# Sixteen graphs through four graph layers on one core: a new order of all five engine queues, and a rebuilt prologue

### Which function is being tuned?

```python
x = ln(x + L0(x, adj))   # 8-head attention under a mask, Wo, norm, feed-forward 128-512-128, norm
x = ln(x + L1(x, adj))   # graph attention: softmax(leaky_relu(el + er) where adj > 0) @ h
x = ln(x + L2(x, adj))   # sum over r = 1..4 of (adj == r) @ x @ weight[r], plus bias
x = ln(x + L3(x, adj))   # two convolutions: elu(x @ root + (adj == 1).T @ x / degree @ rel + b)
```

### What was edited?

Four things change together. (1) All lists of pieces are new, the steady ones too; no steady piece is added or removed. (2) The prologue loads the columns first, then the first weights with the identity, then the first graph; the other weights and the row constants come behind the first pack. The first graph's three projections use three PSUM banks (C_bank and both B banks) instead of one after another in C_bank. ScalarE runs one exponential at the start. Products of weights and constants that every engine waited for before its list began are formed inside the lists. (3) The bounce in DRAM is laid out by head, with the doubled parts written twice, so that a pack is one transfer to 64 partitions for the queries and one for the keys instead of four and four to 16 partitions each. (4) A helper for dummy matmuls is added; its counts are all zero.

```diff
+BUSY = {}
+WARM_UP = (0, 0, 0)
+HI_PARTS, LO_PARTS = ((0, 1), (0, 2)), ((2, 3), (1, 3))
...
 PE_ORDER = order("""
-    attn.V.4@1 attn.V.5@1 attn.V.6@1 mid.V.7 attn.S.0 attn.S.1 late.agg.0 late.agg.1 mid.turn_ctx.0 late.agg.2
-    attn.S.2 attn.S.3 attn.S.4 late.agg.3 mid.turn_back.0 late.rel.0 attn.S.5 mid.wo.0 late.agg.4 late.agg.5 attn.S.6
-    attn.S.7 attn.S.8 late.rel.1 next.proj.0 late.agg.6 late.agg.7 attn.S.9 attn.S.10 late.rel.2 mid.turn_z.0
...
+    attn.S.0 attn.S.1 attn.S.2 late.agg.0 late.agg.1 mid.turn_ctx.0 attn.S.3 late.agg.2 late.agg.3 mid.turn_back.0
+    late.rel.0 attn.S.4 attn.S.5 mid.wo.0 late.agg.4 attn.S.6 late.agg.5 attn.S.7 attn.S.8 late.rel.1 late.agg.6
+    attn.S.9 late.agg.7 next.proj.0 attn.S.10 attn.S.11 attn.S.12 late.rel.2 mid.turn_z.0 next.proj.1 late.rel.3
...
 DVE_ORDER = order("""
...
-    mid.gat_max.3@2 attn.S.29@1 mid.gat_top.0@2 attn.S.30@1 attn.S.31@1 next.barred.0@0 late.rel_mask.0 late.is_one.0
-    late.rel_mask.1 late.root.1@3 late.pre.1@3 late.elu.1@3 next.barred.1@0 late.resid.1@3 mid.gat_inv.0@2
-    attn.no_edge.0@1 late.stats.1@3 mid.resid.3@2 mid.stats.3@2 mid.moments.3@2 mid.apply.3@2 late.moments.1@3
-    mid.low.0@2 next.barred.2@0 attn.S.0 attn.S.1 mid.ctx.0 late.rel_mask.2 attn.S.2 attn.S.3 attn.S.4 late.rel_mask.3
-    late.apply.1@3 attn.S.5 mid.resid.0 mid.stats.0 mid.moments.0 attn.S.6 attn.S.7 mid.apply.0 attn.S.8 attn.S.9
-    next.proj.0 attn.S.10
+    mid.apply.0@2 next.proj.0@0 attn.S.10@1 attn.S.11@1 attn.S.12@1 late.resid.0@3 late.stats.0@3 attn.S.13@1
...
+    mid.gat_max.1@2 mid.gat_max.2@2 attn.S.28@1 mid.gat_max.3@2 attn.S.29@1 mid.gat_top.0@2 attn.S.30@1 late.root.1@3
+    attn.S.31@1 late.pre.1@3 next.barred.0@0 mid.gat_inv.0@2 next.barred.1@0 late.elu.1@3 late.rel_mask.0
+    late.rel_mask.1 late.resid.1@3 late.stats.1@3 late.is_one.0 mid.resid.3@2 mid.stats.3@2 mid.moments.3@2
+    next.barred.2@0 attn.no_edge.0@1 mid.apply.3@2 late.moments.1@3 mid.low.0@2 attn.S.0 attn.S.1 mid.ctx.0
+    late.apply.1@3 attn.S.2 late.rel_mask.2 late.rel_mask.3 attn.S.3 attn.S.4 attn.S.5 mid.resid.0 mid.stats.0
+    attn.S.6 mid.moments.0 attn.S.7 attn.S.8 attn.S.9
...
 POOL_ORDER = order("""
-    mid.y2.0@3 mid.rstd.0@2 mid.x1.0@2 late.rstd.0@3 mid.rstd.1@2 mid.y1.0@2 mid.rstd.2@2 mid.rstd.3@2 late.rstd.1@3
-    next.adj.0 next.adj.1 mid.x.0
+    next.adj.0 next.adj.1 mid.x.0 mid.y2.0@2 mid.rstd.0 mid.x1.0 late.rstd.0 mid.rstd.1 mid.y1.0 mid.rstd.2 mid.rstd.3
+    late.rstd.1
 """)
...
 SP_ORDER = order("""
-    next.xT.0 next.bounce.0@0 next.bounce.1@0 attn.x.0@1 attn.M.1@1 next.pack.0@0 late.store.0@3 attn.pack.1 attn.M.0
+    attn.M.0@1 next.bounce.0@0 attn.M.1@1 next.xT.0 next.bounce.1@0 next.pack.0@0 attn.pack.1 late.store.0@3 attn.x.0
 """)
...
+        def proj_bank(g, n):
+
+            return (C_bank[:, :], B[0], B[1])[n] if first(g) else C_bank[:, :]
...
-            qkv = W_COLS["v"][1]
-            sp.dma_start(wts[:, 0:qkv], weights[:, 0:qkv]).then_inc(qkv_in, 16)
+            early = W_COLS["ident"][1]
+            sp.dma_start(cols[:, :], vec_cols).then_inc(qkv_in, 16)
+            sp.dma_start(wts[:, 0:early], weights[:, 0:early]).then_inc(qkv_in, 16)
             sp.dma_start(x_turned[:, :], xT[0]).then_inc(xT_loaded, 16)
-            sp.dma_start(cols[:, :], vec_cols).then_inc(qkv_in, 16)
-            sp.dma_start(rows[:, :, :].rearrange("p a b -> p (a b)"),
-                         vec_rows.partition_broadcast(P)).then_inc(rows_in, 16)
-            sp.dma_start(wts[:, qkv:], weights[:, qkv:]).then_inc(weights_in, 16)
...
                 if what == "pack":
-                    alone(sp, bounced, g * 64 + 64)
+                    alone(sp, bounced, g * 128 + 128)
...
-                    for dst, parts in ((q_pack, (0, 0, 1, 1)), (k_pack, (2, 3, 2, 3))):
-                        for b, part in enumerate(parts):
-                            src = bounce[p][part].rearrange("(h d) n -> d h n", h=HEADS)
-                            sp.dma_start(dst[b * HEAD:(b + 1) * HEAD, n * GROUP:(n + 1) * GROUP, :].bitcast(F32),
-                                         src[:, n * GROUP:(n + 1) * GROUP, :]).then_inc(packed[n], 16)
+                    for dst, src in ((q_pack, bounce[p][0]), (k_pack, bounce[p][1])):
+                        sp.dma_start(dst[0:PACK, n * GROUP:(n + 1) * GROUP, :].bitcast(F32),
+                                     src[n * GROUP:(n + 1) * GROUP].rearrange("h b d n -> (b d) h n")
+                                     ).then_inc(packed[n], 16)
...
+            act.wait_ge(pool_consts, 3)
+            nc.scalar.activation(act_first[:, :], minus_one[:, :], ACT.Exp)
             act.wait_ge(qkv_in, 32)
```

More of the change, by code:

```diff
@@ L139 @@
[L139 to L143, removed]
@@ new lines @@
+    late.agg.6@0 late.agg.7@0 next.proj.0@3 late.rel.2@0 mid.turn_z.0@1 attn.S.10@2 attn.S.11@2 attn.S.12@2
+    late.rel.3@0 mid.ff1.0@1 mid.ff1.1@1 attn.S.13@2 attn.S.14@2 next.proj.1@3 attn.S.15@2 attn.S.16@2 mid.ff1.2@1
+    mid.ff1.3@1 attn.S.17@2 next.proj.2@3 attn.M.0@2 mid.ff2.0@1 mid.ff2.1@1 mid.ff2.2@1 mid.ff2.3@1 attn.T.0@2
+    attn.S.18@2 attn.S.19@2 late.turn_y3.0@0 attn.T.1@2 late.near1.0@0 late.near1.1@0 attn.T.2@2 attn.S.20@2
+    attn.S.21@2 late.root.0@0 late.near_w.0@0 attn.T.3@2 attn.T.4@2 attn.T.5@2 attn.S.22@2 attn.V.0@2 attn.T.6@2
@@ L182 @@
 ACT_ORDER = order("""
[L183 to L186 removed]
+    next.proj.0@0 mid.z.0@2 mid.ff1.0@2 mid.ff1.1@2 next.proj.1@0 mid.ff1.2@2 mid.ff1.3@2 late.high.0@3 attn.M.0@1
@@ L187 @@
+    next.proj.2@0 late.degree.0@3 attn.T.0@1 attn.T.1@1 late.y3.0@3 late.near.0@3 attn.T.2@1 attn.T.3@1 attn.T.4@1
+    attn.T.5@1 late.elu.0@3 attn.T.6@1 late.part.0@3 late.h1.0@3 attn.T.7@1 attn.T.8@1 attn.T.9@1 mid.y1.0@2
+    attn.T.10@1 late.part.1@3 mid.h.0@2 mid.leaky.0@2 attn.T.11@1 mid.h.1@2 mid.leaky.1@2 mid.leaky.2@2 mid.leaky.3@2
     mid.gat_top.0@2 late.near.1@3 attn.T.12@1 attn.T.13@1 mid.gat_exp.0@2 mid.gat_exp.1@2 mid.gat_exp.2@2
-    mid.gat_exp.3@2 attn.T.14@1 attn.T.15@1 attn.M.1@1 mid.gat_turn.0@2 mid.gat_turn.1@2 attn.C.0@1 mid.gat_turn.2@2
@@ L202 @@
[L202 to L206 removed]
+    next.proj.0@1 next.proj.1@1 attn.M.0@0 next.proj.2@1 attn.T.0@0 attn.T.1@0 attn.T.2@0 attn.T.3@0 attn.T.4@0
@@ L207 @@
+    attn.T.31@1 mid.high.0@0 mid.C.1@1 late.agg.0@0 mid.back.0@1 late.agg.1@0 late.agg.2@0 late.agg.3@0
 """)
 ACT_DRAIN = order("""
[L209 to L212 removed]
@@ L233 @@
-    late.degree.0@15 late.high.0@15 late.y3.0@15 late.near.0@15 late.elu.0@15 late.part.0@15 late.part.1@15
-    late.h1.0@15 late.near.1@15 late.elu.1@15
+    next.proj.0@15 mid.z.0@13 next.proj.1@15 mid.ff1.0@13 mid.ff1.1@13 mid.ff1.2@13 mid.ff1.3@13 attn.M.0@14
+    late.degree.0@12 next.proj.2@15 late.high.0@12 attn.T.0@14 late.y3.0@12 attn.T.1@14 late.near.0@12 attn.T.2@14
+    attn.T.3@14 attn.T.4@14 late.elu.0@12 attn.T.5@14 attn.T.6@14 late.part.0@12 late.h1.0@12 attn.T.7@14 attn.T.8@14
@@ new lines @@
+    attn.T.9@14 mid.y1.0@13 late.part.1@12 attn.T.10@14 mid.h.0@13 mid.leaky.0@13 mid.leaky.1@13 mid.h.1@13
+    attn.T.11@14 mid.leaky.2@13 mid.leaky.3@13 late.near.1@12 mid.gat_top.0@13 attn.T.12@14 attn.T.13@14
+    mid.gat_exp.0@13 mid.gat_exp.1@13 mid.gat_exp.2@13 mid.gat_exp.3@13 attn.M.1@14 attn.T.14@14 attn.T.15@14
+    late.elu.1@12 mid.gat_turn.0@13 mid.gat_turn.1@13 mid.gat_turn.2@13 mid.gat_turn.3@13 attn.T.16@14 attn.T.17@14
+    attn.T.18@14 attn.T.19@14 attn.T.20@14 attn.T.21@14 attn.T.22@14 attn.T.23@14 attn.T.24@14 attn.C.0@14
@@ new lines @@
+    attn.T.25@14 attn.T.26@14 attn.T.27@14 attn.T.28@14 attn.T.29@14 attn.T.30@14 attn.T.31@14 mid.high.0@13
+    mid.C.1@14 late.agg.0@13 late.agg.1@13 mid.back.0@14 late.agg.2@13 late.agg.3@13 mid.z.0@14 mid.ff1.0@14
+    mid.ff1.1@14 mid.ff1.2@14 mid.ff1.3@14 attn.M.0@15 late.high.0@13 late.degree.0@13 attn.T.0@15 attn.T.1@15
+    late.y3.0@13 late.near.0@13 attn.T.2@15 attn.T.3@15 attn.T.4@15 attn.T.5@15 attn.T.6@15 late.elu.0@13 attn.T.7@15
+    late.part.0@13 attn.T.8@15 attn.T.9@15 late.h1.0@13 late.part.1@13 mid.y1.0@14 attn.T.10@15 attn.T.11@15
@@ L235 @@
+    mid.gat_turn.3@15 mid.high.0@15 late.agg.0@15 late.agg.1@15 late.agg.2@15 late.agg.3@15 late.degree.0@15
+    late.high.0@15 late.y3.0@15 late.near.0@15 late.elu.0@15 late.part.0@15 late.part.1@15 late.h1.0@15 late.near.1@15
+    late.elu.1@15
 """)
@@ L237 @@
 DVE_ORDER = order("""
-    attn.S.11@1 late.resid.0@3 attn.S.12@1 attn.S.13@1 attn.S.14@1 attn.S.15@1 next.proj.1@0 late.stats.0@3
-    late.moments.0@3 attn.S.16@1 attn.S.17@1 late.apply.0@3 late.degree.0@3 late.low.0@3 mid.resid.1@2 mid.stats.1@2
-    mid.moments.1@2 attn.S.18@1 attn.S.19@1 mid.apply.1@2 attn.S.20@1 attn.S.21@1 late.root.0@3 late.pre.0@3
-    mid.stats.2@2 attn.S.22@1 late.elu.0@3 mid.moments.2@2 attn.S.23@1 attn.S.24@1 mid.apply.2@2 attn.S.25@1
-    late.part.0@3 attn.S.26@1 attn.S.27@1 late.part.1@3 mid.gat_max.0@2 mid.gat_max.1@2 attn.S.28@1 mid.gat_max.2@2
@@ L248 @@
-    next.proj.0 attn.S.10
```

(111 more changed lines are left out.)

349 lines of the change are left out of this document (167 added, 182 removed).

### What did one profiled run look like?

How to read it: one execution, slowest core, us unless ns; L and a number is a source line. 1 busy time by engine, 2 the same in 40 slices (tenths; PEclk the granted TensorE clock), 3 DMA queues, 4 the chain that set the end, 5 groups by cost and what they waited for, 6 DMA issues and landing times. The chain is left out here.

```text
span 1294.5 us, 20372 instructions
## 1 busy us (share of the span) xinstructions
PE 1195.2 (92%) x6790; PEld 738.0 (57%) x6790; DVE 968.8 (75%) x3018; ACT 701.0 (54%) x1412; POOL 284.7 (22%) x346
## 2 busy tenths in 40 slices
PE   3999999999999999999999999999999999999764
PEld 1445665656656565665656565565656656666542
DVE  3657496978879686887979788797868788795534
ACT  1245566483736647383754737375573837466422
POOL 3102130403131130313123021312303131222210
PEclk9999999999999999999999999999999999999887
DMA  8640513524251342525144252414325141400000
GB/s 203 146 67 25 99 50 50 107 34 86 58 87 50 58 99 34 98 49 84 50 62 95 34 114 41 76 50 66 90 38 119 34 74 42 82 2 1 9 9 9
DMA packets 42920, 83.38 MB, mean 64 GB/s; under 512 B 7104, under 2 KB 7744, under 8 KB 42688
## 3 DMA queue, kind: packets, MB, share of 16 engines
q1 hardware_dynamic: 38208, 65.31, 24.5%
q0 software_dynamic: 4608, 16.78, 7.7%
HBM read 77.60 MB, written 20.97 MB: 76 GB/s over the span
## 5 line engine op out<-in xcount | busy, mean ns | idle before, releaser
L1047 DVE CUSTOM_DVE_ANT_0 ring<-ring,barred 128x512 f32<-128x512 f32 x512 | 346.2, 705 | 69.2 <-PE ring L662 60.1
L889 ACT ACTIVATE probs<-ring 128x512 f32<-128x512 f32 x512 | 277.9, 597 | 134.1 <-PE ring L680 132.7
L662 PE MATMUL ring<-k_pack,q_pack 65*128 65x512 f32 x512 | 251.5, 540 | 44.1 <-DVE maxima L1047 35.3
L678 PE MATMUL ring<-q_pack,k_pack 66*128 66x512 f32 x512 | 245.1, 524 | 3.8 <-DMA q_pack<-shift 2.5
L680 PE MATMUL ring<-barred,ident 128*128 128x512 bf16 x512 | 204.4, 399 | 0.0
L1255 POOL TENSOR_TENSOR spread_mid<-moments_mid,eps_tile 128x4 f32<-128x4 f32 x64 | 13.5, 211 | 672.2 <-DVE moments_mid L1065 672.2
L662 PEld LDWEIGHTS ring<-k_pack,q_pack 65*128 65x128 f32 x512 | 99.9, 199 | 105.1 <-DVE maxima L1047 54.0
L960 ACT ACTIVATE agg_T<-B_bank 128x512 f32<-128x512 f32 x64 | 38.2, 596 | 192.7 <-PE B_bank L783 192.7
L695 PE MATMUL C_bank<-probs,values 128*32 128x512 f32 x1024 | 123.8, 602 | 0.0
L678 PEld LDWEIGHTS ring<-q_pack,k_pack 66*128 66x128 f32 x512 | 101.2, 198 | 34.2 <-ACT probs L889 13.6
L680 PEld LDWEIGHTS ring<-barred,ident 128*128 128x128 bf16 x512 | 50.5, 99 | 109.2 <-issue 95.2
(11 more groups left out here) (140 smaller groups left out, 2112.7 us busy)
## 6 DMA issues: line engine op xcount, KB each, us to landing
q_pack<-bounce SPq DMA_DIRECT2D x128, 128.0 KB, 3.9
k_pack<-bounce SPq DMA_DIRECT2D x128, 128.0 KB, 5.6
codes<-adj POOLq DMA_DIRECT2D x16, 512.0 KB, 5.3
codesT<-adjT POOLq DMA_DIRECT2D x16, 512.0 KB, 5.2
x_turned<-xT SPq DMA_DIRECT2D x16, 256.0 KB, 3.1
bounce<-q_hi SPq DMA_DIRECT2D x16, 256.0 KB, 3.1
bounce<-q_lo SPq DMA_DIRECT2D x16, 256.0 KB, 3.3
bounce<-k_hi SPq DMA_DIRECT2D x16, 256.0 KB, 3.5
```

What stands on the lines that cost most here:

```text
L662: nc.tensor.matmul(bank_of(g, "S", n)[:, :], q_pack[0:ONE_ROW + 1, h, t * P:(t + 1) * P], k_pack[0:ONE_ROW + 1, h, :], start=True, stop=Tr ...
L678: nc.tensor.matmul(bank_of(g, "T", n)[:, :], k_pack[:, h, kt * P:(kt + 1) * P], q_pack[:, h, :], start=True, stop=False)
L889: nc.scalar.activation(probs[slot % 4][:, j, :], bank_of(g, "T", n)[:, :], ACT.Exp, scale=SCALE).then_inc(exped, 1)
L1047: nc.vector.tensor_tensor_reduce(out=bank, in0=bank, in1=barred[p][:, n % TILES, :], scale=1.0, scalar=-3e38, op0=ALU.add, op1=ALU.max, ac ...
```

### What were the times without the change?

| what | value |
|---|---|
| time, median of 3 runs | 1299.09 us (1297.57 to 1299.68) |
| the profiled execution's own time, and its span | 1296.46 us, 1294.5 us |
| busy share: TensorE, weight load, VectorE, ScalarE, GpSimd | 92%, 57%, 75%, 54%, 22% |
| TensorE busy in the window 135 to 210 us | 75.00 of 75 us |
| TensorE busy in each of the twelve windows of 75 us from 210 to 1110 us | 71.69 to 72.25 us |
| granted TensorE clock in those twelve | 0.98 of full speed (first of them 1.00) |
| TensorE busy in the last 110 us | 73.7 us |

### Faster or slower?

The edit saved 2.5% of the run time.

The changed kernel takes 1266.64 us (median of 4 runs, 1262.15 to 1270.83) against 1299.38 us before; the ratio is 0.975, with a 95% interval of 0.9714 to 0.9787. The profiled execution took 1270.83 us, its span is 1268.8 us. The forecast was 1238 us, 1226 to 1257: faster was right, but the time lies 9.6 us above the range.

What follows compares the result with a forecast made beforehand. TensorE was taken to bound the steady part, with one standstill in every 75 us iteration. From 1299 us, 51 (steady), 7 (prologue) and 3 (ramp and drain) were subtracted, giving 1238 us, between 1226 and 1257.

Steps and rivals of the forecast that it cites:

- one collision: Steady iteration: late.apply.1 meets GpSimd's sums; separating them saves 2.75 us gap plus 1.5 us lower clock, 51 us over twelve.
- pass one by one: Steady iteration: late.apply.1's four VectorE instructions seem to pass singly between GpSimd's sums, taking 5.00 us instead of 1.11.
- The feared second collision: Steady lists, path of mid.low.0: an equal collision, 2.75 us more in each of twelve iterations, about 1325 us; slower had chance 0.03.
- three banks, the early table load and fewer transfers: Prologue: these bring TensorE's first score from 29.08 us to about 22 us, a gain of 7 us.
- Some 3 us: Ramp and drain: the new lists may give this much, though their chains are not shortened.

### Why was the prediction wrong?

**The steady iteration: right, and the cause of the gain.** The forecast named one collision: VectorE's normalisation late.apply.1 falls on GpSimd's three sums, a score's maximum comes late, TensorE stands still 2.75 us and runs at the lower clock for a while behind it; the new list separates the two, which was sized at 4.2 us in each of twelve iterations, 51 us. Measured from one graph's attention output to the next, the two traces give 47.7 us over twelve iterations (74.9 us each before, 71.0 after). That the collision alone is the cause is shown both ways: with only this piece moved ahead of the relation masks in the kernel before, it took 1249.31 us, 49.8 us less; with only this piece put back in the changed kernel, it took 1340.11 us in a single execution, 73.5 us more than the changed kernel. A detail was wrong: the four VectorE instructions did not pass one by one between GpSimd's; one of them took 4.23 us and the others 0.34 each. The feared second collision, on the path of mid.low.0, did not come: TensorE stood still for 0.2 of 70 us in most steady windows.

The Trainium skill, page "SBUF — State Buffer", section "Who interferes with whom", says that a VectorE instruction in a two-port mode, which tensor_scalar can enter, and a GpSimd instruction contend for a shared port pair, and that the loser is blocked for the whole instruction. The trace agrees in kind, with 4.23 us against 0.34, though no row names the mode; the hold lasted over several GpSimd instructions of 1.28 us, not over one.

**The prologue: wrong, and the main cause of the miss.** The step that failed is "three banks, the early table load and fewer transfers should bring it to about 22 us: 7 us". The first two did their part: with the old bounce (the queries and keys written to DRAM) put back in the changed kernel, the last of its four writes is issued at 11.62 us instead of 17.58. The third did not: the first score starts at 40.96 us instead of 29.08. And the third iteration, which the forecast did not look at, begins with a wait of 5.4 us and some 7 us at half clock. By the end of the ramp the change has lost 19.9 us where 7 to 10 were to be gained: 7.4 us by the end of the first graph's attention, 3.9 in the second iteration and 8.6 in the third.

What the forecast overlooked is that "fewer transfers" counted only the packs, the reads back from DRAM. The writes ahead of them became eight instead of four per graph, and with their new layout (eight groups of 16 rows) they filled only half of the DMA engines' time: 2 MB at some 190 GB/s, over 10 us, where the old writes of 1 MB went at 312 to 459 GB/s in the slices of the run with the old packs and no code loads beside them. The new packs are only 2 us quicker (7.5 us from issue to the first score, against 9.4).

Three runs carry this. With the old bounce and packs put back the changed kernel took 1249.55 us, 17.1 us less, out of the 28.6 us by which the forecast was missed. With the doubled bytes and the new packs kept, and only the layout changed so that each write has 128 rows at one stride, it took 1253.06 us, 13.6 us less, and the writes went at 368 instead of 187 GB/s. So the layout accounts for most of the cost in time; what the doubled bytes add is not shown, as the ranges of these two runs overlap. In both runs the third iteration fell from 79.3 to 71.3 us. For the prologue the layout is less clear: its first score came 4.5 us earlier, and the one with the old packs 7.3 us, but with the layout alone the clock rose later and the first graph's attention ended only 0.4 us earlier. The third run had the code loads of the next graphs held back: with the writes of graph 2 started at 110 instead of 138 us it took 1254.22 us, 14.4 us less than with the loads held alone. So the slow writes cost time where nothing hides them, which is shown for the third iteration. The steady iterations hide them almost wholly: with either layout an iteration takes 71 us, and in the changed kernel TensorE waited 2.9 us for packs from 500 to 1000 us.

The Trainium skill, page "DMA: Bandwidth & Descriptors", section "Why a DMA increments its semaphore by 16 and not by 1", says that a transfer runs on the largest number of engines up to 16 that divides the slowest dimension of both sides. By that rule the new writes, whose slowest dimension in DRAM is 8, get 8 engines, and the trace agrees: a busy share of 0.506 for them, and of 1.02 at 128 rows with one stride.

**The code loads: overlooked.** GpSimd's new ramp list issues the adjacency codes of the next two graphs at 10 us instead of 33. From 12 to 24 us they take most of the engines, as the DMA view of the changed kernel in that window shows (packets, MB, share of 16 engines):

```profile
q0 software_dynamic: 549, 2.02, 85.9%
q1 hardware_dynamic: 188, 0.37, 9.0%
```

q0 is GpSimd's queue with the codes, q1 SyncE's with the bounce. With these loads held back the first score came 8.8 us earlier, more than any other single change here gave, but the time, 1268.57 us, did not fall: in the traces 6 us of the gain were left at the end of the first graph's attention and at the end of the span, and four executions of the changed kernel alone lie 8.7 us apart. Only together with the old packs did TensorE start its scores at 23.85 us, near the 22 us of the forecast, and then at 1246.93 us, which can't be told from 1249.55 with the old packs alone.

**Ramp and drain orders: no gain.** "Some 3 us" were forecast for the new lists there. In the second iteration of the ramp TensorE's granted clock is at its lower level for 17.0 us (from 102.4 and from 122.9 us), where the kernel before has 3.4, and the iteration takes 66.2 us instead of 62.3. The bounce is not the reason: with the old bounce and packs it was 17.0 us again, and 66.5 us. With the code loads held as well it was 6.8 us, and 63.9 us. What brings the clock down there was not traced. The drain took 109.5 us against 107.1, and between 106.6 and 112.1 us in the profiles of variants that share its lists, so neither a gain nor a loss is shown.

Taken together: 51 us of gain in the steady part came as 48, 7 us in the prologue and part of 3 in the ramp came as a loss of 20. The net of 33 us between the medians is less than the 49.8 us that the one moved piece gives by itself. The best variant, with the old packs and the code loads held, took 1246.93 us; in its trace the ramp ends 4.6 us ahead of the kernel before, twelve iterations give 52.0 us, and the drain takes 3.5 us more. So against the forecast of 1238 us it lacks some 2 us of the prologue and the 3 us of the ramp and drain lists, and the rest is the drain and the scatter of its executions (1243.21 to 1255.53 us).

### What carries over to other kernels?

A wait that comes back once in every iteration is worth reading to its single instruction: one VectorE instruction of 4.23 us among others of 0.34, with GpSimd busy just then, was worth 50 us of 1299, and moving one piece of one list removed it. When a change cuts the number of transfers on one side of a round trip through DRAM, count the bytes, the transfers and the outermost dimension of the other side too, and look at the busy share of the DMA engines: here a flat 0.5 with nothing else running went with an outermost dimension of 8, and 128 rows at one stride doubled the rate, from 187 to 368 GB/s. And a slow transfer that a steady iteration hides must still be priced in the prologue and the ramp, where no other work hides it: here 8.0 us in one iteration of the ramp. Last, an earlier first piece of work need not bring an earlier end: follow the gain through the next milestones before counting it.

### What did the runs show of the hardware?

- The hold between VectorE and GpSimd seems to go both ways. In the changed kernel a GpSimd sum of 128x4 elements that takes 0.20 us elsewhere took 1.10 us beside VectorE's barred.2 and no_edge. VectorE waited some 1.2 us for GpSimd behind it, as it did before (1.4 us); TensorE's waits show none of it.
- The two DMA queues did not share evenly: from 12 to 24 us GpSimd's queue moved 2.02 MB and SyncE's 0.37 MB, though both had work waiting. With the bounce at 128 rows of one stride, SyncE's share in the same window was 17.3%, GpSimd's 87.7%.
- A granted clock of 1.00 in the first 70 us of the kernel before is a gap in the record: its first entry is at 70.7 us. The weight load of a score took 0.29 us there, as in the changed kernel where the record says 0.50, and 0.19 us at full clock. Both kernels made their first scores at the lower level, until 70.7 and 71.7 us. A start of the scores 11.9 us later was 7.4 us later by the end of the first graph's attention.
- When the clock rises for the first time is not the same in every execution. In the changed kernel with the one piece put back, whose ramp lists are the same, the first score started at 40.87 us against 40.96, but the granted clock stayed at 0.50 until 82.9 instead of 71.7 us, and the first graph's attention ended at 97.4 instead of 93.5 us. TensorE was at work from 41 us on in both.
